# Staggering the adjacency row tiles over three steps, with a fourth row buffer, in a two-layer graph kernel

**Trace summary.** One profiled execution on the slowest core, in us unless ns is written; L12 is line 12 of the kernel. 1 busy time (PEld: TensorE's weight loads), 2 busy tenths in 40 slices (PEclk: granted clock), 3 DMA queues, 4 the chain that ended last, 5 costly groups with the idle time before them and its releaser, 6 DMA issues.

```text
span 1372.7 us, 17748 instructions
## 1 busy us (share of the span) xinstructions
PE 1131.2 (82%) x6546; PEld 685.3 (50%) x6546; DVE 1010.5 (74%) x1685; ACT 773.4 (56%) x947; POOL 105.6 (8%) x89
## 2 busy tenths in 40 slices
PE   0172868686868686899899999999999999999988
PEld 0021434343434343454466666566665675666676
DVE  6686454646464654118899899898998998989977
ACT  1462454545454545452287576775875757757667
POOL 0142010101010201010000100100001001000000
PEclk9686888888889888899999999999999999999999
DMA  9414142424242414101110010010110100101110
GB/s 237 153 47 145 55 144 71 147 68 145 70 145 70 153 62 138 47 0 52 49 31 24 24 55 24 24 55 16 32 54 20 59 24 24 55 17 32 39 32 16
DMA packets 81769, 91.07 MB, mean 66 GB/s; under 512 B 5393, under 2 KB 72210, under 8 KB 81682
## 3 DMA queue, kind: packets, MB, share of 16 engines
q1 hardware_dynamic: 81682, 89.94, 21.3%
HBM read 64.75 MB, written 25.17 MB: 66 GB/s over the span
## 4 chain that ended last, share of the span: by engine, by line
PE 56%; DMA 14%; DVE 11%; ACT 8%; issue 6%; SPq 4%; POOL 0%; DVEq 0%; ACTq 0%
PE banks L1260 22%; PE banks L1275 8%; PE banks L1279 8%; PE banks L1277 8%; DMA small<-rows_scratch 5%; DMA rows_scratch<-adj_pair 4%; PE banks L792 4%; DVE big L419 3%; SPq L269 3%; ACT small L630 2%; DMA adj_pair<-in_adj 2%; PE banks L778 2%; ACT small L619 2%; DMA rows_scratch<-small 2%; DVE adj_pair L403 2%
## 5 line engine op out<-in xcount | busy, mean ns | idle before, releaser
L1260 PE MATMUL banks<-small,h2t 128*128 128x512 f16 x1536 | 372.1, 382 | 24.1 <-DVE big L1047 21.5
L778 PE MATMUL banks<-small,big 128*128 128x512 f16 x1024 | 254.5, 407 | 95.9 <-ACT small L630 95.9
L1182 ACT ACTIVATE small<-small,exp_bias,exp_scale 128x512 f32<-128x512 f32 x256 | 206.6, 807 | 185.3 <-DVE small L1085 184.7
L1275 PE MATMUL banks<-v_hi,small 128*128 128x257 f16 x1024 | 282.5, 276 | 4.8 <-ACT rows_c L1203 4.8
L1279 PE MATMUL banks<-v_hi,small 128*128 128x257 f16 x1024 | 281.9, 275 | 0.0
L1277 PE MATMUL banks<-v_lo,small 128*128 128x256 f16 x1024 | 281.6, 275 | 0.0
L1260 PEld LDWEIGHTS banks<-small,h2t 128*128 128x128 f16 x1536 | 148.8, 98 | 170.8 <-DVE big L1047 33.3
L778 PEld LDWEIGHTS banks<-small,big 128*128 128x128 f16 x1024 | 103.9, 103 | 230.9 <-issue 88.8
L1047 DVE SCALAR_TENSOR_TENSOR big<-adj_pair,banks 128x512 f32<-128x512 uint8 x256 | 175.0, 684 | 27.3 <-PE banks L1260 13.1
L630 ACT ACTIVATE small<-big 128x1024 f16<-128x1024 uint8 x128 | 129.0, 1046 | 104.3 <-DVE big L419 52.7
L1094 DVE TENSOR_TENSOR small<-small 128x512 f16<-128x512 f32 x256 | 178.2, 696 | 11.6 <-ACT small L1188 9.5
(11 more groups left out here) (118 smaller groups left out, 754.3 us busy)
## 6 DMA issues: line engine op xcount, KB each, us to landing
small<-rows_scratch SPq DMA_DIRECT2D x128, 128.0 KB, 2.9
adj_pair<-in_adj SPq DMA_DIRECT2D x64, 256.0 KB, 2.8
adj_pair<-in_adj SPq DMA_DIRECT2D x22, 512.0 KB, 4.1
rows_scratch<-adj_pair SPq DMA_DIRECT2D x22, 512.0 KB, 2.6
small<-in_adj SPq DMA_DIRECT2D x10, 512.0 KB, 4.4
rows_scratch<-small SPq DMA_DIRECT2D x10, 512.0 KB, 2.6
h2t<-in_x SPq DMA_DIRECT2D x8, 512.0 KB, 14.2
rows_a<-in_x SPq DMA_DIRECT2D x8, 512.0 KB, 7.0
```

The source lines that it names most:

```text
L778: last = nc.tensor.matmul(res_ps[c % 2][:, h, :], h_j[:, k, s, h * P:(h + 1) * P], st[:, k % ST_RING, :], start=(k == 0 and s == 0), stop= ...
L1182: nc.scalar.activation(p_32[:, slot, :], p_32[:, slot, :], ACT.Exp, bias=exp_bias[:, :], scale=exp_scale[:, :])\
L1260: last = nc.tensor.matmul(qk_ps[k % QK_RING][:, :], h2t[:, h, s, k * P:(k + 1) * P], t_q[:, h, u, :], start=(n == 0), stop=(n == 5))
L1275: nc.tensor.matmul(pv_ps[t][:, 0:D + 1], p_hi[:, slot, q], v_hi[:, k, 0:D + 1], start=(k == 0), stop=False)
```

**Timings so far.**

| | us |
|---|---|
| median of 3 runs | 1375.54 |
| the profiled execution's own time | 1374.49 |
| its span | 1372.7 |
| TensorE busy (span) | 1131.2 (82%) |
| VectorE busy | 1010.5 (74%) |
| ScalarE busy | 773.4 (56%) |
| GpSimd busy | 105.6 (8%) |
| store of one row tile, issue to landing | 2.6 |
| one block load back (a quarter of a tile) | 2.9 |
| load of one raw row tile | 4.1 to 4.4 |
| a scan (`scan`) | 4.42 |
| a threshold (`over`) | 1.99 |

**Computes.**

```python
_, idx = jax.lax.top_k(fake_edge_mask.astype(jnp.float32), N_NEIGHS)   # first 16 set columns
res = jnp.sum(x[idx], axis=1) / N_NEIGHS
hidden = x + res
out = jax.nn.relu(hidden @ W1 + b1) @ W2 + b2
...
h = jnp.maximum(_layernorm(x, axis=-1), 0.0)
x = x + _L0_gnn_ref(h, adj, adj, L0_gnn_W1, L0_gnn_b1, L0_gnn_W2, L0_gnn_b2)
h = jnp.maximum(_layernorm(x, axis=-1), 0.0)
x = x + _L1_gnn_ref(h, adj, L1_gnn_Wq, L1_gnn_Wk, L1_gnn_Wv)           # masked attention
```

**Change tried.** A fourth buffer for raw rows is added, in a part of `v_lo` that is not yet used. A raw tile is loaded into a buffer once the rows that were in it have been stored (it was: once they had been loaded back in blocks), three tiles ahead of its store, and the load is issued between the store and the block loads of a tile. On VectorE one step cuts tile n, transposes tile n - 1, and scans and fills tile n + 2. `over` is issued on ScalarE one or two tiles earlier against its selections. The cast of h to its high half moves from VectorE to GpSimd. The transposition of h2 and the value products move two or three k-steps later in TensorE's chunk, and `value_low` moves to the start of VectorE's next chunk. In the diff below the first `step` is SyncE's, `h_halves` GpSimd's, the second `step` and the loop that calls it VectorE's, and the list that begins with `mlp_in` ScalarE's.

```diff
-TR_H2_AT = [16, 19]
-VALUES_AT = [24, 27]
+TR_H2_AT = [19, 22]
+VALUES_AT = [26, 29]
...
-NAT_RING, BLK_RING = 3, 2
+NAT_RING, BLK_RING = 4, 2
...
+    nat_3 = v_lo[:, KT - 8:KT, :].rearrange("p k m -> p (k m)").bitcast(U8)
...
         def load_nat(n):
             if n >= NAT_RING:
-                sp.wait_ge(blk_moved[(n - NAT_RING) % BLK_RING], MOVED * ((n - NAT_RING) // BLK_RING + 1))
+                sp.wait_ge(rows_stored, 16 * (n - NAT_RING + 1))
...
         def step(n):
-            move(n)
-            if 0 <= n - 1 and n - 1 + NAT_RING < TILES:
+            store_rows(n)
+            if n >= 1 and n - 1 + NAT_RING < TILES:
                 load_nat(n - 1 + NAT_RING)
+            load_blk(n)
...
-        def h_low(w):
+        def h_halves(w):
             k = slice(4 * w, 4 * (w + 1))
+            pool.wait_ge(h_relu, 4 * (w + 1))
+            nc.gpsimd.tensor_copy(h_j[:, k, 0, :], x_all[:, k, :]).then_inc(h_hi_done, 1)
             pool.wait_ge(h_hi_done, w + 1)
             nc.gpsimd.tensor_tensor(h_j[:, k, 1, :], x_all[:, k, :], h_j[:, k, 0, :], ALU.subtract)
...
+        def step(n, cut=True):
+            if cut and n < TILES:
+                cut_rows(n)
+            transpose_rows(n - 1)
+            if n + 2 < TILES:
+                scan(n + 2)
+                fill(n + 2)
...
+        for c in range(1, NC):
             first = TC * (c + 1)
...
-            elif c + 1 < NC:
-                fill(first)
-                scan(first + 1)
-                cut_rows(first)
-                fill(first + 1)
-                scan(first + 2)
-                transpose_rows(first)
-                cut_rows(first + 1)
-                add_rows(c - 1)
-                fill(first + 2)
-                transpose_rows(first + 1)
-                ln2_scale(c - 1)
-                scan(first + 3)
-                cut_rows(first + 2)
-                fill(first + 3)
-                transpose_rows(first + 2)
-                cut_rows(first + 3)
-                if c + 2 < NC:
-                    scan(first + 4)
-                transpose_rows(first + 3)
-                for half in range(2):
-                    value_low(c - 1, half, v_ps[half])
+            if c >= 2:
+                for half in range(2):
+                    value_low(c - 2, half, v_ps[half])
+            if c + 1 < NC:
+                step(first + 1)
+                step(first + 2)
+                add_rows(c - 1)
+                cut_rows(first + 3)
+                ln2_scale(c - 1)
+                step(first + 3, cut=False)
+                step(first + 4)
...
             mlp_in(c - 1)
-            mlp_relu(c - 1, range(0, 2))
-            if more:
-                over(first)
-            mlp_relu(c - 1, range(2, HB))
+            mlp_relu(c - 1)
+            over_if(first + 3)
             select(c, 4)
-            if more:
-                over(first + 1)
+            over_if(first + 4)
             select(c, 5)
             select(c, 6)
             ln2_std(c - 1)
             select(c, 7)
+            ln2_rows(c - 1)
             select(c, 8)
-            ln2_rows(c - 1)
+            over_if(first + 5)
             select(c, 9)
-            if more:
-                over(first + 2)
             select(c, 10)
+            select(c, 11)
             copy_h2t(c - 1, 0)
-            select(c, 11)
             select(c, 12)
+            select(c, 13)
             copy_h2t(c - 1, 1)
-            select(c, 13)
-            if more:
-                over(first + 3)
+            over_if(first + 6)
             select(c, 14)
             select(c, 15)
-            for half in range(2):
-                value_high(c - 1, half, v_ps[half])
+            value_high(c - 1, 0, v_ps[0])
             if more:
-                for m in range(4):
-                    select(c + 1, m)
+                select(c + 1, 0)
+                select(c + 1, 1)
+            value_high(c - 1, 1, v_ps[1])
+            if more:
+                select(c + 1, 2)
+                select(c + 1, 3)
```

More of the change, by code:

```diff
@@ L180, in layer0 @@
     assert cut.at <= mem.SMALL
-    nat = [mem.adj_pair[:, 0, :], mem.adj_pair[:, 1, :], nat_2]
+    nat_3 = v_lo[:, KT - 8:KT, :].rearrange("p k m -> p (k m)").bitcast(U8)
+    nat = [mem.adj_pair[:, 0, :], mem.adj_pair[:, 1, :], nat_2, nat_3]
     x_in, x2_sb, h32 = mem.rows_a, mem.rows_b, mem.rows_c
@@ L257, in load_nat, with store_rows, load_blk @@
             if n >= NAT_RING:
-                sp.wait_ge(blk_moved[(n - NAT_RING) % BLK_RING], MOVED * ((n - NAT_RING) // BLK_RING + 1))
+                sp.wait_ge(rows_stored, 16 * (n - NAT_RING + 1))
             sp.dma_start(nat[n % NAT_RING], adj[n * P:(n + 1) * P, :]).then_inc(nat_loaded[n % NAT_RING], 16)
-        def move(n):
+        def store_rows(n):
             sp.wait_ge(rows_ready, n + 1)
             sp.dma_start(rows_dram[n * P:(n + 1) * P, :], nat[n % NAT_RING]).then_inc(rows_stored, 16)
+        def load_blk(n):
             if n >= BLK_RING:
@@ L302, in sync @@
                 load_nat(2)
+        load_nat(3)
         for dst, src in ((wq_sb, wq), (wk_sb, wk), (wv_sb, wv)):
@@ L314, in sync @@
                     step(TC * (c + 1) + t)
-                if t == 1:
+                if t == 2:
                     if c > 0:
@@ L362, in pool @@
         for w in range(NW):
-            h_low(w)
+            h_halves(w)
         pool.wait_ge(b2_ready, 1)
@@ L422, in transpose_rows @@
             last.then_inc(transposed, 1)
-        def h_high(w):
-            dve.wait_ge(h_relu, 4 * (w + 1))
-            nc.vector.tensor_copy(h_j[:, 4 * w:4 * (w + 1), 0, :], x_all[:, 4 * w:4 * (w + 1), :]).then_inc(h_hi_done, 1)
         def ln1_stats(half):
@@ L533, in vector @@
         scan(1)
+        fill(1)
         cut_rows(0)
-        fill(1)
         ln1.begin(0)
@@ L538, in vector @@
         cut_rows(1)
+        ln1_var(ln1_stats(1))
         scan(2)
+        ln1_scale()
+        fill(2)
+        scan(3)
         transpose_rows(0)
-        fill(2)
-        ln1_var(ln1_stats(1))
         cut_rows(2)
-        ln1_scale()
+        fill(3)
         transpose_rows(1)
-        scan(3)
-        fill(3)
+        cut_rows(3)
+        scan(4)
+        fill(4)
         transpose_rows(2)
-        cut_rows(3)
-        h_high(0)
-        h_high(1)
+        scan(5)
+        fill(5)
         transpose_rows(3)
-        h_high(2)
@@ L554, in vector @@
-        scan(4)
-        for c in range(NC):
-            first = TC * (c + 1)
-            if c == 0:
-                h_high(3)
-                fill(first)
-                scan(first + 1)
-                h_high(4)
-                cut_rows(first)
-                fill(first + 1)
-                setup_max()
-                h_high(5)
-                scan(first + 2)
-                h_high(6)
-                transpose_rows(first)
-                cut_rows(first + 1)
-                h_high(7)
-                fill(first + 2)
-                setup_scale()
-                scan(first + 3)
-                transpose_rows(first + 1)
-                cut_rows(first + 2)
-                fill(first + 3)
-                setup_split()
-                transpose_rows(first + 2)
-                cut_rows(first + 3)
-                scan(first + 4)
-                transpose_rows(first + 3)
-            elif c + 1 < NC:
[L583 to L589, removed]
-                add_rows(c - 1)
-                fill(first + 2)
-                transpose_rows(first + 1)
-                ln2_scale(c - 1)
[L594 to L597, removed]
-                cut_rows(first + 3)
-                if c + 2 < NC:
-                    scan(first + 4)
-                transpose_rows(first + 3)
-                for half in range(2):
-                    value_low(c - 1, half, v_ps[half])
@@ new lines, in vector @@
+        cut_rows(4)
+        scan(6)
+        fill(6)
+        setup_max()
+        step(5)
+        step(6)
+        setup_scale()
+        step(7)
+        setup_split()
+        step(8)
+        for c in range(1, NC):
+            first = TC * (c + 1)
+            if c >= 2:
[5 more added lines that the diff above has]
+                add_rows(c - 1)
+                cut_rows(first + 3)
+                ln2_scale(c - 1)
+                step(first + 3, cut=False)
+                step(first + 4)
@@ L683, in scalar @@
         over(1)
-        over(2)
         act.wait_ge(ln_ready, 1)
@@ L687, in scalar @@
         act.wait_ge(h_scaled, 1)
[L688 to L691, removed]
+        h_rows(0)
+        h_rows(1)
+        over(2)
+        h_rows(2)
+        over(3)
         act.wait_ge(a_done, 1)
@@ L698, in scalar @@
         h_rows(3)
-        select(0, 0)
-        select(0, 1)
+        over(4)
         h_rows(4)
-        select(0, 2)
-        select(0, 3)
-        over(TC)
+        over(5)
         h_rows(5)
+        for m in range(4):
+            select(0, m)
+        h_rows(6)
+        over(6)
         select(0, 4)
         select(0, 5)
```

(24 more changed lines are left out.)

**Predicted.** The prediction took a chain of one row tile after another, no engine, to bound the first layer's neighbour sum. Six chunks gaining 16 us each (96) plus 8 in the opening: 1375.5 - 104 = 1271 us, range 1248 to 1312.

**Outcome.** Change in run time: -10.6%.

The changed kernel took 1229.87 us (median of 4 runs, 1227.32 to 1231.79), against 1375.74 us for the kernel before beside it. The ratio is 0.8936, with a 95% interval of 0.8918 to 0.8955: 146 us faster. The profiled execution has a span of 1227.9 us (1372.7 before).

The account below looks back on a forecast made before the run.

Parts of the forecast that it names:

- a chain through VectorE, ScalarE and the DMA queue bound the first layer: First layer's neighbour sum: no engine binds; time goes into one row tile after another, scan to transposition, 68.1 us a chunk.
- the change takes VectorE's waits away and TensorE then sets the pace: First-layer chunks: 8 us of other tiles' work covers store and reload, nearly all VectorE's waits go, TensorE sets the pace.
- The new period of 52 us: Time per first-layer chunk after the change: last chunk's 48.9 us plus 2 to 3 us of waits for ScalarE.
- The old period of 68.1 us: Time per first-layer chunk before the change, from MLP starts at 351.78 and 556.08 us; six chunks gain 16 us each.
- VectorE at 36 us of work and 8 of waits: VectorE's need per first-layer chunk after the change, the waits because the raw load stands ahead of the reload.
- The opening, 8 us: Gain before the first MLP: eight casts move from VectorE to GpSimd and VectorE's tile loop is shorter.
- The last chunk: First layer's chunk without tiles to prepare: 48.9 us, clock 1.00 in most of it; no gain of its own was forecast.
- The way to end slower, a threshold that blocks the selections: ScalarE's early threshold blocks selections, GpSimd's casts delay the first chunk: 2 us a chunk, 10 at start, about 1397; slower 0.04.

**Why the direction was right, and why the gain was larger than the range allowed.**

The prediction was 1271 us in a range of 1248 to 1312; the kernel took 1229.87 us.

- **That a chain through VectorE, ScalarE and the DMA queue bound the first layer, and no engine's work: right, and shown.** With half of TensorE's neighbour products left out, the kernel before still took 69.1 us a chunk (68.7 with all of them) and 1369.7 us in all.
- **That the change takes VectorE's waits away and TensorE then sets the pace: right.** The chunk went from 68.7 to 47.84 us, with TensorE busy 46.0 us of it and VectorE's waits for the reload at 1.5 us in four chunks. This is 125.2 of the 144.9 us between the two profiles up to the last chunk's MLP.
- **The new period of 52 us: the term that failed.** It was the last chunk of the kernel before, 48.9 us, plus some 3 us of waits for ScalarE; the six chunks measured 47.84. Both parts were too high. The last chunk had been taken for one at full clock, but the window read for that began at 564 us, and the chunk begins at 556.08. From there to 565.60 us the clock was 0.73, and the MLP's first product took 9.70 us, where it takes 7.13 at full clock: 2.6 us too many. In the kernel after, the same chunk takes 45.70 us, 3.2 less. And the waits that 2 to 3 us were put down for came to 1.8 us a chunk (10.8 us in six). The period was 4.2 us too long, six times 25 us, more than half of the 41 us by which the prediction missed.
- **The old period of 68.1 us.** It was read from three chunks; all six make 68.7, and 3.6 us in the sum.
- **VectorE at 36 us of work and 8 of waits, below TensorE: right.** It works 38.4 us in a 47.5 us chunk. Its 9 us of waits there are mostly for TensorE's progress. With the raw load ahead of the reload, the reload takes 3.0 us in the median instead of 2.9 and the store 2.9 instead of 2.6; with four buffers and that loading order alone they measured the same 3.0 and 2.9. The stagger hides both.
- **The opening, 8 us: too small.** It gained 16.5. With four buffers alone, the orders unchanged, the first MLP already came 8.0 us earlier. With the new orders but three buffers, it came at 144.29 us, no earlier than before (143.82). So the two work only together here: before, VectorE waited 23.8 us for reloads and 16.2 for raw rows in the opening; with the buffer alone 24.6 and 4.3, with the orders alone none and 30.1, with both none and 4.5. Putting the eight casts back on VectorE in the changed kernel delayed the first MLP by 4.3 us in the profile (1.0 in the medians of the whole).
- **The last chunk: left out.** It gained 3.2 us (48.88 to 45.70), because it starts at full clock.
- **The way to end slower, a threshold that blocks the selections: it did not happen here.** ScalarE does wait for counts, 17.4 us in four chunks, but the selections stay ahead: TensorE waited 2.9 us for them. It is real all the same: with three buffers instead of four, ScalarE waited 66.9 us in 250 us for counts and TensorE 41.4 us for the selections behind them. The fourth buffer is what kept it away.

The main cause of the measured gain, 146 us, is that VectorE no longer stands still between the cut of a tile and its transposition: between them it now does another tile's work while the rows go to DRAM and back. With four buffers and the first threshold ahead of the MLP, but without the staggered orders, the kernel took 1314.45 us, and VectorE waited 86.9 us for reloads in the six chunks; the staggered kernel took 1229.87, with 6.7 us of that wait. TensorE's wait for the selections, which need the last transposition, fell with it from 38.2 to 3.6 us. The stagger needs the fourth buffer: with three, the staggered kernel took 1301.83 us, as each scan waited 3.6 us for raw rows. The parts do not add up: four buffers alone gained 42 us, the threshold alone 48, both 63, the new orders with three buffers 74, and all together 146. With the raw rows and the first threshold out of the way, the reload held the chain up in their place.

The clock multiplies the gain. Of 20.9 us a chunk, 5.3 are matmuls at the full clock of 2.4 GHz instead of a mix with 1.2 GHz. In the kernel before, TensorE stood for up to 9.5 us before a transposition of h2; these rows follow one such wait:

```profile
394.84 1.01 PE L817 MATMUL banks<-ident,small 128*128 128x128 f16 x8 [7.89 <-POOL small L346]
395.65 5.33 PE L778 MATMUL banks<-small,big 128*128 128x512 f16 x12
...
406.88 2.75 PE L778 MATMUL banks<-small,big 128*128 128x512 f16 x12
```

After 7.89 us of standing, the granted clock was 0.51 from 394.84 to 401.00 us and twelve neighbour products took 5.33 us; at clock 1.00, from 406.90 us, twelve took 2.75. Over the six chunks the clock was 0.85; in a chunk with half of the neighbour products left out, and so more idle time, 0.75; with hardly any idle time, 0.99. The Trainium skill, "TensorE: Matmul & The Clock Gate", section "HAM oscillation — how this bites in real kernels", describes the same: waits between bursts of matmuls bring the clock down, and each next burst starts cold. This trace agrees for the long waits, as the rows above show.

Open: the staggered order of VectorE and the earlier thresholds of ScalarE that go with it were not run apart, so how the last 84.6 us divide between them is not shown. Nor were the later places of the h2 transpositions and value products. The trace bounds the first: with four buffers and the early first threshold, TensorE waited only 5.8 us for h2 in six chunks. What moving it would do in the kernel before, where that wait was 53.9 us, is not shown; but with 13 us a chunk of TensorE's work taken out that kernel became no faster there.

**What to carry to other kernels.**

When an engine waits in a chain of short round trips, check whether it can do another item's work between sending and receiving, and count the buffers which that needs: here the reordering without the buffer gave half, the buffer without the reordering less than a third. Take the ideal pace of the engine that will bound next from a stretch that is at full clock from its first product to its last. Look in each engine's order for an instruction that others need early and that stands behind one which waits for a third engine: moving one such instruction was worth 48 us.

**What was not expected of the hardware.**

In the opening, instructions of VectorE and GpSimd stretch each other. The timeline of the kernel after, VectorE and GpSimd rows:

```profile
54.75 1.87 POOL L365 CAST big<-h2t 128x1024 f16<-128x1024 f32 x1
...
56.69 4.41 DVE L390 TENSOR_TENSOR_SCAN small<-adj_pair 128x2048 f16<-128x2048 uint8 x1
56.70 6.31 POOL L367 TENSOR_TENSOR big<-h2t,big 128x1024 f16<-128x1024 f32 x1
...
61.32 1.74 DVE L400 TENSOR_TENSOR_SCAN fill_run<-adj_pair,need,minus_one 128x16 f32<-128x16 uint8 x1
```

A subtraction of GpSimd that takes 2.13 us elsewhere takes 6.31 beside a 4.41 us scan, and VectorE's short scan of 16 columns (part of `fill`), 0.25 us elsewhere, then takes 1.74 us, until the subtraction has ended at 63.01. GpSimd's casts take 1.04 to 4.39 us. So the long scan and the subtraction went one after the other, not side by side, and the short scan waited for the subtraction's end. The Trainium skill, "SBUF — State Buffer", section "SBUF: two separate sides", says so: VectorE and GpSimd share one port pair, which one of them holds for a whole instruction, where VectorE's has two inputs in SBUF. This trace agrees for the scans, which have two inputs in SBUF. The eight casts took VectorE 7.3 us (0.91 each), and moving them to GpSimd brought 1.0 us in the medians and 4.3 in the profiled opening: less than their own time. That the shared ports are the reason was not tested apart.
